# Expert splits and plane adds on VectorE, a new order for the last attention step and the tail, and two row norms of each batch on ScalarE, in a cross-attention and mixture-of-experts kernel

**Profile.** The page is one execution under the profiler, slowest core; times in us unless marked ns, Lnnn a source line. Parts: engine busy times, 40 slices in busy tenths (PEclk is TensorE's granted clock), DMA queues, the critical chain, the costliest instruction groups (busy, mean ns, idle before and its releaser), DMA issues.

```text
span 563.5 us, 10457 instructions
## 1 busy us (share of the span) xinstructions
PE 487.4 (87%) x3400; PEld 444.2 (79%) x3400; DVE 395.9 (70%) x880; ACT 309.1 (55%) x561; POOL 344.2 (61%) x330
## 2 busy tenths in 40 slices
PE   6899988989998889789889876949998999998673
PEld 5577777789998789688789875849897999996563
DVE  4754656777699596695787866886885676645985
ACT  4367455764747456365294542927565787764210
POOL 5497867547354764647665536735777777672970
PEclk9999999999998999899899997778898999998986
DMA  6246059999999920102012442444766666736922
GB/s 215 76 147 226 3 188 279 333 298 312 308 336 326 328 86 35 50 1 75 11 44 76 157 175 71 139 128 149 242 198 184 199 197 209 202 115 218 409 89 74
DMA packets 33912, 97.32 MB, mean 173 GB/s; under 512 B 5213, under 2 KB 22469, under 8 KB 33093
## 3 DMA queue, kind: packets, MB, share of 16 engines
q1 hardware_dynamic: 26389, 76.43, 42.7%
q0 software_dynamic: 6912, 19.93, 9.4%
q10 hardware_dynamic: 560, 0.30, 0.3%
HBM read 74.33 MB, written 60.06 MB: 239 GB/s over the span
## 4 chain that ended last, share of the span: by engine, by line
PE 50%; DVE 21%; POOL 11%; issue 10%; ACT 4%; DMA 2%; SPq 0%; DVEq 0%; POOLq 0%; ACTq 0%
PE bank L507 32%; PE bank L719 7%; POOL slots L1901 6%; PE bank L544 3%; PE bank L564 3%; PE bank L774 2%; POOL choices L1923 2%; DVE qnT_lo L382 2%; DVE qn L1321 1%; DVE acc L1685 1%; POOL rs_n L1807 1%; DMA kv_z<-in_ctx 1%; PE bank L810 1%; DVE kv_z L1234 1%; DVE ew L382 1%
## 5 line engine op out<-in xcount | busy, mean ns | idle before, releaser
L1923 POOL DMA_INDIRECT choices<-ybuf,dest_tile x80 | 77.6, 970 | 28.1 <-issue 18.9
L1901 POOL DMA_INDIRECT slots<-zrow,slot_row x64 | 65.3, 1020 | 28.1 <-issue 18.0
L1807 POOL TENSOR_TENSOR rs_n<-rs_n,half 128x16 f32<-128x16 f32 (+1 forms) x24 | 71.5, 2979 | 2.0
L507 PE MATMUL bank<-ew,zTr_hi 128*128 x320 | 63.4, 296 | 2.2 <-DVE zTr_lo L382 2.2
L507 PEld LDWEIGHTS bank<-ew,zTr_hi 128*128 128x128 f32 x320 | 52.9, 203 | 2.5 <-issue 2.4
L507 PE MATMUL bank<-ew,zTr_lo 128*128 x160 | 47.0, 294 | 0.0
L507 PE MATMUL bank<-xnT_hi,w_hi 128*128 128x256 f32 x128 | 38.8, 303 | 3.0 <-DVE xnT_lo L382 3.0
L719 PE MATMUL bank<-w_hi,h_hi 128*128 128x256 f32 x128 | 39.1, 305 | 0.0
L719 PE MATMUL bank<-w_lo,h_hi 128*128 128x256 f32 x128 | 38.8, 303 | 0.0
L719 PE MATMUL bank<-w_hi,h_lo 128*128 128x256 f32 x128 | 38.7, 303 | 0.0
L507 PE MATMUL bank<-W_hi,qnT_hi 128*128 128x256 f32 x128 | 37.3, 292 | 1.5 <-DVE qnT_lo L382 1.5
(11 more groups left out here) (243 smaller groups left out, 1728.6 us busy)
## 6 DMA issues: line engine op xcount, KB each, us to landing
slots<-pad_block SPq DMA_DIRECT2D x16, 2304.0 KB, 24.1
zg<-slots SPq DMA_DIRECT2D x80, 144.0 KB
fin<-choices SPq DMA_DIRECT2D x16, 512.0 KB, 10.5
ew_raw<-in_experts SPq DMA_DIRECT2D x16, 384.0 KB, 3.9
qn<-in_L_xattn_w SPq DMA_DIRECT2D x4, 512.0 KB, 4.4
acc<-in_x SPq DMA_DIRECT2D x4, 512.0 KB, 5.8
out<-acc SPq DMA_DIRECT2D x4, 512.0 KB, 2.9
choices<-ybuf,dest_tile POOLq DMA_INDIRECT x80, 3.3
```

The source lines that it names most:

```text
L507: last = pe.matmul(out_, a, b, start=(n == 0 and m == 0), stop=(n == len(chunks) - 1 and m == 2))
L1807: return pool.tensor_tensor(dst, dst, half[0:dst.shape[0], 0:n], ALU.pow)
L1901: pool.indirect_dma_start(slots, bass.IndirectOffsetOnAxis(slot_row[:, a % 2, TOPK * t + j:TOPK * t + j + 1], 0), zrow[:, a % 2, t, :], No ...
L1923: pool.indirect_dma_start(choices, bass.IndirectOffsetOnAxis(dest_tile[:, k % 8, t:t + 1], 0), ybuf[k % 8][:, t, :], None).then_inc(y_out[ ...
```

**Old kernel.**

| | before |
|---|---|
| median of three runs | 568.83 us |
| the profiled execution's own time | 565.23 us |
| its span in the profile | 563.5 us |
| PE busy | 487.4 us (87%) |
| VectorE (DVE) busy | 395.9 us (70%) |
| GpSimd (POOL) busy | 344.2 us (61%) |
| ScalarE (ACT) busy | 309.1 us (55%) |
| PE busy in 204 to 242 us (attention step 4) | 32.17 of 38 us |
| PE busy in 431 to 504 us (second half of the expert loop) | 72.99 of 73 us |
| PE and VectorE busy in 521 to 563 us (tail) | 24.61 and 32.93 of 42 us |

**Computes.**

```python
# x (8, 256, 256), context (8, 77, 256); layernorm without gain unless g, b are given
def xattn(Q, K, V):                        # Q = layernorm(x), K = V = context
    q, k, v = split16(ln(Q, g1, b1) @ wq), split16(ln(K, g1, b1) @ wk), split16(ln(V, g1, b1) @ wv)
    out = (l2norm(q) @ l2norm(k).T) @ v    # no softmax: a product of matrices for each head
    x = Q + merge(out) @ wo + bo
    return x + gelu(ln(x, g2, b2) @ w1 + b1) @ w2 + b2
def ffn(x):                                # x of all 2048 rows
    scores = sigmoid(x @ router.T)         # 16 experts in 4 groups
    # of scores + e_bias: the best 2 groups (by the sum of their best 2), in them the best 4 experts
    # weight: score / sum of the 4 scores * 2.5
    routed = sum over the 4 experts of weight * (silu(x @ gate.T) * (x @ up.T)) @ down.T
    return routed + (silu(x @ sh_gate.T) * (x @ sh_up.T)) @ sh_down.T
x = x + xattn(layernorm(x), context, context)
x = x + ffn(layernorm(x))
```

**Change tried.** Five expert splits move from GpSimd to VectorE, which makes all 16. The row norms that turn a batch's rows into the residual rows and into the rows of the queries are made by ScalarE, at the end of a step, as activations with scale and bias; GpSimd's scales, which wait for VectorE's statistics, get two more operations for the bias. In the last step the splits, the routing of batch 5 and the attention norm stand in a new order; the routing of batch 6 moves from ahead of the expert loop into its pairs 0 to 5, that of batch 7 one pair later, and GpSimd's scatters of batch 6 behind the results of the first two pairs. In the tail VectorE adds all four planes of each block by itself, GpSimd none; the high and low parts of two of the four blocks for the shared experts are made in the loop, and the first products of the shared experts move from the loop's last pairs behind it.

```diff
...
@@ -618,7 +610,7 @@
                 else:
-                    pe.wait_ge(row_made, NB - 1)
+                    pe.wait_ge(score_made, NB - 1)
                 for k in range(KC):
@@ -639,6 +631,8 @@
                     pe.wait_ge(tables_made, 1)
+                if a == FIRST_NB:
+                    pe.wait_ge(zT_made, NB)
                 for t in range(TT):
...
@@ -779,12 +768,12 @@
                 if k == 0:
-                    experts_split(14)
+                    pe.wait_ge(e_split, 14)
                     pe.wait_ge(plan_made, 1)
-                if k == 4:
-                    experts_split(15)
-                if k == 10:
-                    experts_split(E)
+                if k == 5:
+                    pe.wait_ge(e_split, 15)
+                if k == 11:
+                    pe.wait_ge(e_split, E)
                 if k == FIRST // 2:
@@ -878,8 +867,8 @@
             attend(7)
+            mlp_down(6, 0)
             positions(5)
-            mlp_down(6, 0)
             middle_transposes(7)
@@ -887,13 +876,12 @@
             mlp_up(7, 3)
-            logits(6)
             plan_rows(0)
             mlp_down(7, 0)
+            logits(6)
             mlp_down(7, 1)
...
             tile_transposes(1)
-            positions(6)
             for k in range(PAIRS + 2):
@@ -905,18 +893,16 @@
                     last_transposes(7)
-                if k == 2:
+                if k == 3:
+                    positions(6)
                     logits(7)
-                if k == 6:
+                if k == 7:
                     positions(7)
...
                     plan_rows(1)
-                if k == PAIRS - 1:
-                    up(0, 0)
-                if k == PAIRS:
-                    up(0, 1)
-            up(1, 0)
-            up(1, 1)
+            for o in range(SH):
+                up(o, 0)
+                up(o, 1)
             for tb in range(TB):
@@ -972,6 +958,18 @@
 
+            def row_norms(a):
+                act.wait_ge(x_rstd, a + 1)
+                if a > 1:
+                    act.wait_ge(x1_made, a - 1)
+                if a:
+                    act.wait_ge(a_raw, a)
+                for n, rows_ in ((0, Q[a % 2]), (1, Qn0)):
+                    for t in range(TT):
+                        last = act.activation(rows_[:, t * D:(t + 1) * D], acc[:, a, t * D:(t + 1) * D], ACT.Identity,
+                                              bias=shift_xq[:, n, t:t + 1], scale=rs_xq[:, n, t:t + 1])
+                last.then_inc(Qn0_made, 1)
+
             def weights_hi(n):
...
@@ -1043,9 +1042,12 @@
                 act.wait_ge(zT_made, BB * (tb + 1))
-                if tb:
+                if tb > 1:
                     for i in (2 * tb, 2 * tb + 1):
                         act.wait_ge(y_out[i], 32 * (PAIRS // 8))
+                elif tb == 1:
+                    for i in range(2):
+                        act.wait_ge(scattered[i], 16 * TT * TOPK * (NB // 2))
                 else:
...
@@ -1117,6 +1120,8 @@
                 squares(b + 1, 1)
+                if live(b + 2):
+                    row_norms(b + 2)
             for b in range(NB - 1):
@@ -1166,16 +1171,16 @@
             h_high(6, 0)
+            expert_hi(0)
             queries_hi(7, 1)
...
             z_copy(5)
+            expert_hi(1)
             gelus(6, 2)
             h_high(6, 2)
+            scores(5)
             gelus(6, 3)
             h_high(6, 3)
-            scores(5)
-            expert_hi(0)
-            expert_hi(1)
             expert_hi(2)
@@ -1183,17 +1188,19 @@
             expert_hi(5)
+            expert_hi(6)
             gelus(7, 1)
             h_high(7, 1)
-            expert_hi(6)
+            expert_hi(7)
             gelus(7, 2)
...
             z_copy(6)
+            expert_hi(8)
             gelus(7, 3)
             h_high(7, 3)
+            for n in range(9, 14):
+                expert_hi(n)
             scores(6)
-            for n in range(7, 14):
-                expert_hi(n)
             tile_z_hi(0)
@@ -1206,24 +1213,27 @@
                 if k == 1:
-                    expert_hi(14)
                     z_copy(7)
                 if k == 2:
+                    expert_hi(14)
+                if k == 4:
+                    scores(7)
                     expert_hi(15)
-                    scores(7)
                 if k == 20:
...
                     expert_hi(17)
-                if k == 28:
+                if k == 26:
                     z_high(0)
-            for tb in range(TB):
-                shared_silu(SH * tb)
-                shared_hi(SH * tb)
-                if tb + 1 < TB:
-                    z_high(tb + 1)
-                shared_silu(SH * tb + 1)
-                shared_hi(SH * tb + 1)
+                if k == 30:
+                    z_high(1)
+            for o in range(SH * TB):
+                shared_silu(o)
+                shared_hi(o)
+                if o == 2:
+                    z_high(2)
+                if o == 4:
+                    z_high(3)
 
@@ -1360,21 +1370,14 @@
                 dve.wait_ge(x_in, 16 * (a // 2 + 1))
+                if a:
+                    dve.wait_ge(x_stats, a)
                 stats(st_x, acc[:, a, :], x_part)
...
                 mean_variance(st_x, mv_x, x_part, a).then_inc(x_stats, 1)
-
-            def x_normalize(a):
-                dve.wait_ge(x_rstd, a + 1)
-                normalize(Q[a % 2], acc[:, a, :], mv_x, rs_x)
-
-            def Q_normalize(a):
-                if a:
-                    dve.wait_ge(a_raw, a)
-                normalize(Qn0, acc[:, a, :], mv_x, rs_q2).then_inc(Qn0_made, 1)
 
@@ -1458,6 +1461,9 @@
                 dve.wait_ge(pos_raw, a + 1)
+                dve.wait_ge(c_made, a + 1)
+                if a == FIRST_NB:
+                    dve.wait_ge(score_made, NB)
                 if a > 1:
...
@@ -1555,8 +1556,6 @@
                 W_low(b + 1, 1)
-                if live(b + 2):
-                    x_normalize(b + 2)
                 W_low(b + 1, 2)
@@ -1565,8 +1564,6 @@
                     group_mask(b - 2)
-                if live(b + 2):
-                    Q_normalize(b + 2)
                 mlp_in_low(b)
@@ -1678,12 +1675,12 @@
                 a = acc[:, BB * tb:BB * (tb + 1), :].rearrange("p b n -> p (b n)")
-                if tb < 2:
+                dve.wait_ge(fin_in[tb], 16 * TOPK)
+                if tb < 3:
                     dve.wait_ge(y_added, tb + 1)
-                for i in range(2):
-                    dve.wait_ge(pair_added, 2 * tb + i + 1)
-                    last = dve.tensor_tensor(a, fin[tb][2 * i][:], a, ALU.add)
-                    if i == 0 or tb > 1:
+                for j in range(TOPK):
+                    last = dve.tensor_tensor(a, fin[tb][j][:], a, ALU.add)
+                    if j < 3 or tb == 3:
                         link(last)
@@ -1692,41 +1689,42 @@
             queries_lo(7, 1)
+            expert_low(0)
             h_low(6, 1)
+            expert_low(1)
             h_low(6, 2)
-            expert_low(0)
-            h_low(6, 3)
             group_scores(5)
...
             choose(5)
-            combine_weights(5)
-            expert_low(1)
             attended(7)
             attended_variance(7)
+            h_low(6, 3)
+            combine_weights(5)
+            attended_norm(7)
+            slot_rows(5)
             expert_low(2)
-            slot_rows(5)
-            attended_norm(7)
+            mlp_in_low(7)
             plan_counts(0)
...
             rows_stats(6)
-            mlp_in_low(7)
             plan_tiles(0)
+            expert_low(3)
             z_norm(6)
...
             expert_low(4)
+            expert_low(5)
             h_low(7, 1)
             expert_low(6)
+            plan_tables(0)
             h_low(7, 2)
-            plan_tables(0)
+            expert_low(7)
+            expert_low(8)
             h_low(7, 3)
-            expert_low(8)
-            group_scores(6)
-            group_mask(6)
-            choose(6)
-            combine_weights(6)
+            expert_low(9)
             expert_low(10)
...
             rows_stats(7)
+            expert_low(11)
             expert_low(12)
@@ -1742,24 +1740,30 @@
                 if k == 0:
+                    z_norm(7)
+                    group_scores(6)
+                if k == 1:
+                    group_mask(6)
+                if k == 2:
+                    choose(6)
+                    expert_low(14)
+                if k == 3:
+                    combine_weights(6)
+                if k == 4:
+                    expert_low(15)
+                if k == 5:
                     slot_rows(6)
-                    z_norm(7)
-                if k == 1:
-                    expert_low(14)
-                if k == 2:
-                    expert_low(15)
-                if k == 4:
                     group_scores(7)
                     group_mask(7)
-                if k == 5:
+                if k == 6:
                     choose(7)
```

(91 more changed lines are left out.)

**After the run.** The edit cost 1.9% of the run time.

The changed kernel takes 579.09 us (median of 4 runs, 577.65 to 579.5), the one before in the same runs 568.52 us (565.93 to 569.13): 1.0193 times as long, 95% interval 1.0162 to 1.0225, so 10.6 us slower. The forecast was 563 us.

A forecast was written before the change was run, and what follows sets the result against it. GpSimd was to pace attention steps 3 to 5 and its scatters the loop's second half, VectorE's adds the tail. Steps 3.3 us slower, loop 1 us and tail 8 us faster: -5.7, about 563 us, range 555 to 570.

The forecast's parts named there:

- leave VectorE where it waits for GpSimd anyway: Attention steps 3 to 5: the four row norms leave VectorE at a place where it waited for GpSimd; no gain given.
- The two operations on GpSimd: Attention steps 3 to 5: two more small ops ahead of the scatters, about 1.1 us for both; three steps 3.3 us slower.
- let the loop start 6 us sooner: Last step: splits in VectorE's holes and batch 6's routing out of the way start the expert loop some 6 us earlier.
- most is given back: First half of the expert loop: 28 GpSimd scatters, one every 1.27 us, delay the second half; net 1 us faster.
- a stronger case of 8 us: Expert loop: routing of batches 6 and 7 delays the second half 8 us, 572 us; slower by over 0.2% had 0.15.
- The tail: Behind the expert loop: VectorE makes all 16 plane adds in 19.5 us, output near 556 against 563.5, 8 us faster.
- some 28 us of work: Tail: VectorE's adds, shared adds and last two shared products behind roughly 525 us, so it ends near 553.

**Why the prediction was wrong.**

The kernel became 10.6 us slower (579.09 against 568.52 us) where 5.7 us faster were forecast. The main cause is that two pieces were moved to where other engines stand and wait for them. The routing of batch 6, moved into the expert loop with the scatters that hang on it, costs 17.0 us (with it alone put back the kernel took 562.07 us). The row norms, moved to ScalarE, cost 12.5 us (with them alone put back it took 566.61 us). With both put back the kernel took 551.11 us, where the two costs by themselves would give 549.6, so they are independent, and what is left of the change is worth some 17 us: the new tail alone takes 6.2 us off the kernel before (562.21 against 568.39 us, interval 3.8 to 9.8), and the rest, some 11 us, falls to the splits on VectorE with the new order of the last step, which were not run by themselves.

**The row norms: their place on VectorE was judged for the attention steps only.** The prediction said that they leave VectorE where it waits for GpSimd anyway, and gave the stage ahead of the steps no term. In that stage, which makes the keys, VectorE may compute the next batch's mean and variance only behind the norms of the batch before. These had become the last of ScalarE's list, and in VectorE's list the key norm that PE needs stands behind that wait. VectorE stood still for 9.25 us, the key norm came 6.0 us late, and the first MLP down 9.0 us late. Against that, what was taken off VectorE there was four operations in 1.37 us. With the norms made sooner on ScalarE, one line moved and no work less, the wait was 3.93 us and the kernel took 573.21 us, 5.9 us less. The code showed this: the wait of `x_mean_variance` for the norms (`Qn0_made`) had stayed while its releaser changed engine. The other 3 us come behind the key norm: PE's granted clock was 0.59 from 75 to 80 us and 0.78 from 90 to 95, where it had been 1.00, and PE waited 2.60 us instead of 1.37 for a copy of ScalarE's that now stands behind the norms of the second batch. The 9.0 us are certain to some 2 us: in the profile of the kernel with the new tail alone, whose code up to there is that of before, the first MLP down came 2.2 us later than in that of before (135.50 against 133.28 us for its first product), with PE at a granted clock of 0.66 from 85 to 90 us, where it had been 1.00.

**The two operations on GpSimd: forecast 3.3 us, measured 6.8 us in the three steps.** The prediction let them hold up each step's row of scatters by 1.1 us, and their own price was about right. From the MLP down to the first scatter of the next step it takes 1.5, 0.6 and 1.0 us longer in attention steps 3, 4 and 5, together 3.1 us. The other 3.7 us (2.6, 0.0 and 1.1) come behind the scatters, and the prediction had no term for them: PE makes the four transposes of the attention norm and the 12 query products that stand ahead of the MLP down at a lower clock. In step 3 PE stands idle for 4.52 us until 206.65 us, and its clock goes from its higher to its lower level. Columns are the stretch and its length, busy us and number of instructions of PE, PEld, DVE, ACT and POOL, then the granted clock, the busy share of the DMA engines and GB/s; the rows are busy time by stage of the changed kernel:

```profile
202.00:204.00 2.00, 0.13 (x1) 0.00 (x0) 0.00 (x0) 1.02 (x1) 1.62 (x3) 1.00 0.57 228
204.00:206.00 2.00, 0.00 (x0) 0.00 (x0) 1.09 (x1) 0.00 (x0) 1.92 (x3) 0.86 0.19 74
206.00:208.00 2.00, 1.35 (x6) 1.26 (x7) 1.90 (x8) 0.20 (x1) 0.12 (x1) 0.50 0.00 0
208.00:210.00 2.00, 2.00 (x6) 1.61 (x5) 1.86 (x5) 1.45 (x3) 0.57 (x2) 0.50 0.00 0
210.00:212.00 2.00, 2.00 (x6) 1.52 (x6) 0.90 (x3) 0.00 (x0) 2.00 (x1) 0.50 0.00 0
212.00:214.00 2.00, 2.00 (x16) 1.85 (x15) 0.24 (x1) 1.30 (x2) 0.62 (x1) 0.93 0.00 0
```

A granted clock of 0.50 is 1.2 GHz, 1.00 is 2.4 GHz. The 12 query products that ran at the lower level took 4.90 us where the same took 2.77 us before. In the eight profiles they took 2.77 us in the two in which PE had stood idle for 1.86 us ahead of the transposes, and 4.33 to 4.90 us in the six in which it had stood for 3.40 to 4.55 us. All four kernels with the norms on ScalarE are among the six, with a step 3 of 39.5 to 40 us against 36.0 before. But two with the norms on VectorE are as well: there GpSimd's first scatter of the step waited for a DMA that writes the padding into the slots. So the kernel before has this dip in some executions too, and these 2.6 us are not surely the change's.

**The last step: the gain was larger than forecast, and came from something else.** The prediction let the loop start 6 us sooner, in part because the routing of batch 6 was out of the way. The loop started 11.4 us sooner against the end of the attention steps, and with the routing put back ahead of the loop it started just as soon (59.0 against 59.4 us behind the MLP down of batch 5), and so it did with the norms put back as well (59.1 us). Taking the routing out bought nothing; what is left for the gain are the splits and the rest of the order.

**The first half of the loop: the mechanism was right, the size was not.** The prediction named it: GpSimd must end both last scatters before the second half can load. It held "most is given back", 5 us, and a stronger case of 8 us as the way to the other side. Measured are 14.4 us. The term that was mis-sized is the time from the loop's start to the first scatter of batch 6. It was 24.9 us (382.46 to 407.34), before the change 6.7 us. The rows of that scatter are made behind the sixth pair in VectorE's list, and the sixth pair's product (silu times up, on VectorE) comes 18.0 us behind the first's. That is not because VectorE routes between the pairs: it was 17.1 us before the change and 18.0 us with the routing put back ahead of the loop. GpSimd stood idle in that time for 12.10 and 9.54 us. Of the 18.2 us that the row of scatters starts later it makes good 4.2 (34.2 us against 38.4), since it has 28 scatters in it instead of 30 and no gaps. The loss then shows in two places: from the sixth pair's product to the 15th's it takes 36.7 us against 30.5, with one wait of 2.65 us of VectorE for a scatter of results that stands in the same row (the rest of this was not taken apart), and then PE waits 8.5 us for the rows of the 17th pair against 2.7. With the routing's pieces one to two pairs sooner inside the loop, the last scatter came 7.3 us sooner and the kernel took 574.05 us, 5.0 us less, though 2.1 of the 7.3 us are a sooner end of the attention steps in that profile. In every kernel run, the second half began 7.7 to 8.2 us behind the last scatter into the slots, and PE stood waiting for it. So this row of scatters sets the second half.

**The tail: forecast 8 us, measured 4.8 us in the traces and 6.2 us by the medians.** The mechanism was right: without GpSimd's adds beside it VectorE makes four plane adds in 5.00 us, where two took 5.51. Mis-sized was the time behind VectorE's first shared add. The prediction held some 28 us of work there, with two shared products. It took 34.5 us (539.94 to 574.42): four shared products and a low part stand behind that add in the new order, and 4.6 us are waits for ScalarE and PE. That the add itself ended 4.5 us sooner, counted from the first shared product (12.2 us instead of 16.7), made up for a part.

The sum in the traces is 9.0 + 6.8 - 11.4 + 14.4 + 0.3 - 4.8 = 14.3 us (0.3 us in the second half of the loop). The medians differ by 10.6 us: the profiled execution of before was one of its faster ones (565.23 us), that of the changed kernel its slowest (579.5 us), so each term may be off by some us.

**What to carry to other kernels.**

When work moves to another engine, look for every wait on its semaphore and at what stands behind that wait in the waiting engine's list. A wait that cost nothing while the producer was the same engine can hold up the whole list.

Before work is moved "out of the way", find what it feeds, not only what it delays. Here 17 us were lost because a long serial row of GpSimd scatters hung on a routing that was itself not what held the start of the loop back.

A change that bundles several moves can hide its good half. Undone one by one, this one had 29.5 us of losses (12.5 and 17.0) and about 17 us of gains, and the kernel with the good part alone took 551.11 us against 568.01 us before.

**What the runs showed of the hardware.**

A scatter's issue on GpSimd, otherwise 0.96 us, took 4.15 and 5.17 us at two places of the last step where VectorE worked through a run of splits. From the timeline of the changed kernel:

```profile
361.25 1.71 POOL L1921 DMA_INDIRECT slots<-zrow,slot_row  x1 [0.30 <-issue]
...
363.26 4.15 POOL L1921 DMA_INDIRECT slots<-zrow,slot_row  x1 [0.30 <-issue]
363.29 1.82 DVE L374 TENSOR_TENSOR ew<-ew_raw,ew 128x768 fp32r<-128x768 f32 x2
...
365.63 0.95 DVE L374 TENSOR_TENSOR ew<-ew_raw,ew 128x768 fp32r<-128x768 f32 x1
...
367.71 5.17 POOL L1921 DMA_INDIRECT slots<-zrow,slot_row  x1 [0.30 <-issue]
367.89 1.82 DVE L374 TENSOR_TENSOR ew<-ew_raw,ew 128x768 fp32r<-128x768 f32 x2
369.63 0.68 DVE L374 TENSOR_TENSOR h_lo<-hf,h_hi 128x512 fp32r<-128x512 f32 x1
370.23 1.82 DVE L374 TENSOR_TENSOR ew<-ew_raw,ew 128x768 fp32r<-128x768 f32 x2
```

Both end 0.8 us behind the last split of a run: 367.41 against 366.58 us, and 372.88 against 372.05. VectorE's times do not grow there; only GpSimd's do. Not every scatter beside splits is held: with the routing put back ahead of the loop, the last one of the same row began at 366.30 us, two splits ran from 366.72 to 368.54, and the scatter took 1.32 us. What decides it is not shown. The first tile loads of the expert loop start behind this row of scatters, at 375.43 us, so splits on VectorE can still hold GpSimd up. What it costs was not measured by itself.

The Trainium skill, in "SBUF — State Buffer", "Who interferes with whom", says that a VectorE instruction with two inputs in SBUF contends with a GpSimd instruction that reads SBUF. The splits and the plane adds are such instructions, and the trace agrees: 2.76 us for an add beside GpSimd's adds (5.51 us for two, in the kernel before), 1.25 us without them (5.00 us for four, in the changed one). The same section infers that such an instruction does not hold up the building of a DMA's descriptors; the two slow scatters above, with 4.15 and 5.17 us, speak against that for indirect ones, though the one of 1.32 us shows that it does not always happen.
